# Attention in batches of four key tiles, and another order of the first tiles of the layer norm

### What is the reference?

```python
xn = layernorm(x)                                   # x: 8 x 2048 x 1024
q, k, v = xn @ Wq.T, xn @ Wk.T, xn @ Wv.T           # 16 heads of 64
w = sigmoid(q @ k.T / 8)
attn = (w / (w.sum(-1, keepdims=True) + 1e-6)) @ v
x = x + attn @ Wo.T + ffn(xn)                       # ffn: three cycles of a coupling net
```

### Which lines change?

A group's 16 key tiles go in four batches of four. The ring of sigmoids has eight places instead of six (the two new ones are the output's tiles, which are used only after the attention); the three PSUM buffers of the scores stay. In the layer norm, tiles 0 and 1 get their scales alone, tiles 2 and 3 together, the later ones in fours as before. The loads go in the order: tile 0, first half of the values' weights, tile 1, second half, tiles 2 and 3. TensorE makes the first tile's values before the second tile's transposes, and VectorE and ScalarE follow in their orders.

```diff
-BATCHES = [3, 3, 3, 3, 2, 2]
+BATCHES = [4] * 4
+LN_GROUPS = [(0, 1), (1, 2), (2, 4), (4, 8), (8, 12), (12, 16)]
...
-        sig = [C[:, 12288 + r * 1024: 13312 + r * 1024] for r in range(4)] + [w[:, :] for w in wblk]
+        sig = [C[:, 12288 + r * 1024: 13312 + r * 1024] for r in range(4)]
+        sig += [w[:, :] for w in wblk] + outt
...
-            for t in range(4):
-                sp.dma_start(x_sb[t], x_tile(t)).then_inc(x_in[t], 16)
-                if t == 0:
+            for i in range(2):
+                sp.dma_start(x_sb[i], x_tile(i)).then_inc(x_in[i], 16)
+                if i == 0:
                     sp.dma_start(ident[:, :], ident_s.ap()).then_inc(ident_in, 16)
-            for i in range(2):
                 sp.dma_start(wv_st[0][:, i * 2048:(i + 1) * 2048].rearrange("p (k o) -> p k o", k=4),
                              v_cols(i)).then_inc(wv_in[i], 16)
+            for t in range(2, 4):
+                sp.dma_start(x_sb[t], x_tile(t)).then_inc(x_in[t], 16)
...
             transposes(0)
+            values(0, 0)
             transposes(1)
-            for t in range(NTT):
+            for t in range(1, NTT):
+                if t + 1 < NTT:
+                    transposes(t + 1)
                 values(0, t)
-                if t + 2 < NTT:
-                    transposes(t + 2)
...
-            for t in range(4):
-                stats(t)
+            stats(0)
             scales(0)
             value_weights(0)
             low_half(0)
+            stats(1)
+            scales(1)
             value_weights(1)
-            for t in range(4, NTT):
-                stats(t)
-                if t % 4 == 3:
-                    scales(t // 4)
-                if t > 4:
-                    low_half(t - 4)
-            for t in range(NTT - 4, NTT):
+            stats(2)
+            stats(3)
+            scales(2)
+            for t in range(1, NTT):
                 low_half(t)
-                if t < NTT - 2:
+                if t < NTT - 4 and t % 4 in (1, 2):
+
+                    g0 = t + 3 if t % 4 == 1 else t + 4
+                    stats(g0)
+                    stats(g0 + 1)
+                    if t % 4 == 2:
+                        scales(ln_group(g0))
+                if t in (NTT - 4, NTT - 3):
                     value_weights(t - (NTT - 4) + 2)
...
             normal(0)
             value_weights(0)
+            high_half(0)
+            deviations(1)
             normal(1)
-            high_half(0)
             value_weights(1)
             for t in range(NTT):
                 if t + 2 < NTT:
-                    if t % 4 == 2:
-                        deviations((t + 2) // 4)
+                    if t + 2 == LN_GROUPS[ln_group(t + 2)][0]:
+                        deviations(ln_group(t + 2))
                     normal(t + 2)
...
-                if i >= 6:
-                    act.wait_ge(av_done, i - 5)
-                    act.wait_ge(asum_done, sums_upto(i - 6))
-                act.activation(sig[i % 6], ps[i % 3][:, :], AF.Sigmoid, scale=0.125).then_inc(sig_done, 1)
+                if i >= 8:
+                    act.wait_ge(av_done, i - 7)
+                    act.wait_ge(asum_done, sums_upto(i - 8))
+                act.activation(sig[i % 8], ps[i % 3][:, :], AF.Sigmoid, scale=0.125).then_inc(sig_done, 1)
```

More of the change, by code:

```diff
@@ L253, in sums_upto, with ln_group @@
             return (i // NKT) * 15 + max(i % NKT, 1)
+        def ln_group(t):
+            return [t < hi for _, hi in LN_GROUPS].index(True)
         def x_tile(t):
@@ L640, in value_step @@
                 kt, n, pair = i % NKT, i // NKT, i // 64
-                v, w = v_sb[pair % 2], sig[i % 6]
+                v, w = v_sb[pair % 2], sig[i % 8]
                 pe.wait_ge(sig_done, i + 1)
@@ L716, in stats @@
             def stats(t):
-                g, r = t // 4, t % 4
+                g, r = ln_group(t), t % 4
                 dve.wait_ge(x_in[t % 8], 16 * (t // 8 + 1))
@@ L723, in stats @@
                 dve.wait_ge(bn_done, 2 * (t + 1))
-                if g > 0 and r == 0:
+                if t == LN_GROUPS[g][0] and g > 0:
                     dve.wait_ge(lnv, 7 * g)
@@ L728, in scales @@
             def scales(g):
-                gs = slice(4 * g, 4 * g + 4)
-                dve.wait_ge(ag_done, 4 * (g + 1))
-                dve.tensor_scalar(ve, mvv[:, :, 1], LN_EPS, None, ALU.add).then_inc(lnv, 1)
+                lo, hi = LN_GROUPS[g]
+                gs, m = slice(lo, hi), slice(lo % 4, lo % 4 + hi - lo)
+                dve.wait_ge(ag_done, hi)
+                dve.tensor_scalar(ve[:, m], mvv[:, m, 1], LN_EPS, None, ALU.add).then_inc(lnv, 1)
                 dve.wait_ge(std_done, g + 1)
-                dve.reciprocal(r0, std).then_inc(lnv, 1)
+                dve.reciprocal(r0[:, m], std[:, m]).then_inc(lnv, 1)
                 dve.wait_ge(lnv, 7 * g + 2)
-                dve.tensor_tensor(lt, r0, r0, ALU.mult).then_inc(lnv, 1)
+                dve.tensor_tensor(lt[:, m], r0[:, m], r0[:, m], ALU.mult).then_inc(lnv, 1)
                 dve.wait_ge(lnv, 7 * g + 3)
-                dve.tensor_tensor(lt, lt, ve, ALU.mult).then_inc(lnv, 1)
+                dve.tensor_tensor(lt[:, m], lt[:, m], ve[:, m], ALU.mult).then_inc(lnv, 1)
                 dve.wait_ge(lnv, 7 * g + 4)
-                dve.tensor_scalar(lt, lt, -0.5, 1.5, ALU.mult, ALU.add).then_inc(lnv, 1)
+                dve.tensor_scalar(lt[:, m], lt[:, m], -0.5, 1.5, ALU.mult, ALU.add).then_inc(lnv, 1)
                 dve.wait_ge(lnv, 7 * g + 5)
-                dve.tensor_tensor(rstd[:, gs], r0, lt, ALU.mult).then_inc(lnv, 1)
+                dve.tensor_tensor(rstd[:, gs], r0[:, m], lt[:, m], ALU.mult).then_inc(lnv, 1)
                 dve.wait_ge(lnv, 7 * g + 6)
-                dve.scalar_tensor_tensor(nmr[:, gs], mvv[:, :, 0], -1.0, rstd[:, gs],
+                dve.scalar_tensor_tensor(nmr[:, gs], mvv[:, m, 0], -1.0, rstd[:, gs],
                                          ALU.mult, ALU.mult).then_inc(lnv, 1)
@@ L1078, in _ @@
                             dve.wait_ge(den_done, n - 1)
-                        dve.scalar_tensor_tensor(acc, sig[(i - 1) % 6], ATT_EPS / 128.0, sig[i % 6],
+                        dve.scalar_tensor_tensor(acc, sig[(i - 1) % 8], ATT_EPS / 128.0, sig[i % 8],
                                                  ALU.add, ALU.add).then_inc(asum_done, 1)
@@ L1082, in _ @@
                         dve.wait_ge(asum_done, n * 15 + kt - 1)
-                        dve.tensor_tensor(acc, acc, sig[i % 6], ALU.add).then_inc(asum_done, 1)
+                        dve.tensor_tensor(acc, acc, sig[i % 8], ALU.add).then_inc(asum_done, 1)
                     if kt == 3 and n > 0:
@@ L1111, in normal @@
                 act.wait_ge(x_in[t % 8], 16 * (t // 8 + 1))
-                act.wait_ge(lnv, 7 * (t // 4 + 1))
+                act.wait_ge(lnv, 7 * (ln_group(t) + 1))
                 if t >= 2:
@@ L1125, in deviations @@
             def deviations(g):
+                lo, hi = LN_GROUPS[g]
+                m = slice(lo % 4, lo % 4 + hi - lo)
                 act.wait_ge(lnv, 7 * g + 1)
-                act.activation(std, ve, AF.Sqrt).then_inc(std_done, 1)
+                act.activation(std[:, m], ve[:, m], AF.Sqrt).then_inc(std_done, 1)
             def value_weights(i):
```

### What did one profiled run look like?

The page is one execution under the profiler, slowest core; times in us unless marked ns, Lnnn a source line. Parts: engine busy times, 40 slices in busy tenths (PEclk is TensorE's granted clock), DMA queues, the critical chain, the costliest instruction groups (busy, mean ns, idle before and its releaser), DMA issues.

```text
span 2214.4 us, 38369 instructions; the slowest of 8 cores (2184.3 to 2214.4 us)
## 1 busy us (share of the span) xinstructions
PE 2167.2 (98%) x13940; PEld 1141.3 (52%) x13940; DVE 1305.6 (59%) x1537; ACT 958.8 (43%) x1508; POOL 36.9 (2%) x19
## 2 busy tenths in 40 slices
PE   6999999999999999999999999999999999999999
PEld 3444557687777777777874333333333333333444
DVE  5420452635354444444436999988888888888322
ACT  3421112434343443434435665565666566665111
POOL 2300000000000000000000000000000000000000
PEclk9889999999999999999999999999999999999999
DMA  8141330101010101000041020201010102000332
GB/s 244 66 148 53 98 84 6 38 17 35 6 44 6 35 8 42 16 25 15 16 134 29 20 77 20 58 1 58 1 58 1 58 1 77 1 1 1 95 95 95
DMA packets 72694, 104.25 MB, mean 47 GB/s; under 512 B 3776, under 2 KB 54080, under 8 KB 70464
## 3 DMA queue, kind: packets, MB, share of 16 engines
q1 hardware_dynamic: 72512, 101.80, 15.3%
HBM read 68.24 MB, written 33.55 MB: 46 GB/s over the span
## 4 chain that ended last, share of the span: by engine, by line
PE 86%; DVE 9%; issue 3%; ACT 1%; DMA 0%; DVEq 0%; SPq 0%; ACTq 0%
PE accp L645 16%; DVE slotA L1083 5%; PE sc L468 5%; PE sc L470 5%; PE sc L469 5%; PE sc L630 4%; PE sc L502 4%; PE sc L503 4%; PE sc L504 4%; PE sc L634 4%; PE sc L632 4%; PE sc L702 3%; PE sc L704 2%; PE sc L706 2%; PE sc L572 2%
## 5 line engine op out<-in xcount | busy, mean ns | idle before, releaser
L1299 ACT ACTIVATE slotC<-sc 128x1024 f32<-128x1024 f32 x342 | 336.1, 1024 | 215.3 <-PE sc L635 188.7
L1083 DVE TENSOR_TENSOR slotA<-slotA,slotC 128x1024 f32<-128x1024 f32 x300 | 367.3, 1224 | 32.5 <-ACT slotC L1299 3.4
L645 PE MATMUL accp<-slotC 128*64 128x512 f32 x684 | 327.9, 602 | 0.0
L647 PE MATMUL accp<-slotC 128*64 128x512 f32 x684 | 327.9, 602 | 0.0
L914 DVE TENSOR_TENSOR slotB<-slotB 128x512 f16<-128x512 f32 x168 | 115.7, 689 | 237.0 <-ACT slotB L1231 236.5
L1299 ACT ACTIVATE wblk<-sc 128x1024 f32<-128x1024 f32 x170 | 168.5, 1025 | 107.3 <-PE sc L635 93.6
L630 PE MATMUL sc<-slotC 64*128 64x512 f16 x512 | 195.1, 381 | 1.9 <-ACT co L1283 1.0
L631 PE MATMUL sc<-slotC 64*128 64x512 f16 x512 | 195.2, 381 | 0.0
L468 PE MATMUL sc<-slotA,slotB 128*128 128x512 f16 x512 | 194.9, 381 | 0.0
L469 PE MATMUL sc<-slotA,slotB 128*128 128x512 f16 x512 | 194.8, 380 | 0.0
L470 PE MATMUL sc<-slotA,slotB 128*128 128x512 f16 x512 | 194.8, 380 | 0.0
(11 more groups left out here) (213 smaller groups left out, 4530.0 us busy)
## 6 DMA issues: line engine op xcount, KB each, us to landing
qk_d<-slotB SPq DMA_DIRECT2D x64, 256.0 KB, 3.2
slotC<-qk_d SPq DMA_DIRECT2D x16, 1024.0 KB, 8.3
slotB<-x SPq DMA_DIRECT2D x16, 512.0 KB, 7.9
v_d<-slotB SPq DMA_DIRECT2D x32, 256.0 KB, 2.4
slotC<-v_d SPq DMA_DIRECT2D x8, 1024.0 KB, 13.5
slotA<-x SPq DMA_DIRECT2D x16, 512.0 KB, 5.1
out<-slotA SPq DMA_DIRECT2D x16, 512.0 KB, 3.7
slotB<-w SPq DMA_DIRECT2D x9, 512.0 KB, 7.1
```

The lines of the kernel that those rows point to most:

```text
L645: pe.matmul(acc_b[0:64, :], v[:, kt * 128: kt * 128 + 64], w[:, 0:512], start=(kt == 0), stop=(kt == NKT - 1))
L647: pe.matmul(acc_b[64:128, :], v[:, kt * 128 + 64: kt * 128 + 128], w[:, 512:1024], start=(kt == 0), stop=(kt == NKT - 1)).then_inc(av_done, 1)
L1083: dve.tensor_tensor(acc, acc, sig[i % 6], ALU.add).then_inc(asum_done, 1)
L1299: act.activation(sig[i % 6], ps[i % 3][:, :], AF.Sigmoid, scale=0.125).then_inc(sig_done, 1)
```

### How long did it take before?

| | |
|---|---|
| times of three runs, us | 2195.09, 2288.48, 2484.51 |
| the profiled execution, us | 2216.01 |
| its span on the slowest core (core 3), us | 2214.4 |
| spans of the other seven cores, us | 2184.3 to 2214.3 |
| PE busy | 2167.2 us (98%) |
| DVE busy | 1305.6 us (59%) |
| ACT busy | 958.8 us (43%) |

### Faster or slower?

Slower: a run takes 1.4% more time than it did.

The changed kernel is slower: the ratio to the kernel before is 1.0145, 95% interval 1.0091 to 1.0200. In some executions of either kernel cores of one die ran at a lower granted clock and took longer: those without such cores took 2220.66 and 2220.84 us after and 2195.09 and 2195.99 us before, 25 us or 1.15% apart, and the ratio is larger because it counts one of 2244.95 us that had two such cores.

The account below looks back on a forecast made before the run. The prediction took TensorE to set the pace in the attention. Its terms, -17 us, +32 us and +3 us, summed to +18 us on about 2197 us undisturbed, giving 2215 us, range 2180 to 2260.

Parts of the forecast that it names:

- The saved changes between scores and values: Attention on TensorE: four batches a group instead of six remove 64 of 192 changes between scores and values, -17 us.
- The wait of the fourth score: Attention: each batch's fourth score waits for the first sigmoid to empty its buffer, 0.25 us in 128 batches, +32 us.
- The ring of eight: Attention: the longer ring of sigmoids gives nothing, since TensorE shows no wait for it.
- The start: First tiles: tile one comes earlier, but its product awaits weights and tiles 2 and 3 get scales later; +3 us taken.
- The strongest way to the other side: Attention: the sigmoid's release reaches TensorE earlier than read, so no stall, only the -17 us are left: 2183 us.

### Why the forecast had the way right and the sizes too small

By its ratio the change made the kernel 1.45% slower (0.9 to 2.0%), and the main cause is the attention: with batches of four, the fourth score of each batch waits until the sigmoid of the first has emptied one of the three PSUM buffers. This costs 0.26 us in each of 128 batches. With the first sigmoid of every batch halved in columns, and nothing else changed, the fourth score started 1.96 us into the batch instead of 2.21, the period of a group fell from 27.02 to 25.99 us, and the attention from 874.7 to 847.0 us. The attention's part of the change alone made the kernel slower by 19.5 us (0.9%, 0.6 to 1.2%); the change with the old batches put back was 6 us slower (by its ratio 0.5%, 0.1 to 0.9%). Together that is the 25 us that lie between 2220.7 and 2195.5 us (1.15%). What failed in the forecast of +18 us is the size of two terms: the start, and the end of the attention, which it left out.

- *The saved changes between scores and values* (forecast -17 us): right. With the wait away, a group of four batches took 25.99 us against 26.49 us of six, 0.50 us, or 16 us in 32 groups, which is 0.25 us for each of the two batches saved (forecast 0.26). In the first eight groups VectorE would have kept it from coming in full: the run with the halved sigmoid took 26.75 us a group there.
- *The wait of the fourth score* (forecast +32 us): right in place and size. The forecast put the fourth score 2.2 us into its batch (start of the sigmoid, its duration and the way back to TensorE), and 2.21 us was measured. In full groups it is 1.03 us a group, 33 us in all. The page PSUM — Partial Sum Buffer of the Trainium skill states under Terms that PSUM has eight banks of 2 KiB a partition. By that the three score buffers take two banks each and the two accumulators the rest, so the ring had no place for a fourth buffer; no run here tried to make one.
- *The end of the attention* (not in the forecast): +2 us. TensorE waits 5.2 us instead of 3.0 for VectorE's last sums. In the last group the denominators of the group before, behind the second batch of scores, came 4.4 us later than in the kernel before, and VectorE needed the same 23.64 us from there to its last reciprocal. The attention so came to +19 us where the forecast had +15 us.
- *The ring of eight* (forecast: no effect): right. With the ring kept and the old batches put back the attention took 853.7 to 857.5 us, against 854.8 to 856.3 us before.
- *The start* (forecast "0 to +5 us, +3 us taken"): this term was mis-sized. It is 6.7 us (204.3 to 211.0 us until queries and keys start on core 5; 6.6 to 7.7 us on six cores). The forecast named two waits (the first tile's product for the second half of the weights, and the later scales of tiles 2 and 3), but booked them as an estimate instead of following the engines' orders step by step. The first wait is there, 4.84 us long, but with the weights' second half moved ahead of the second tile's scales it was gone, and only 1 to 3 us came back. The second one sets the pace: a tile's high half stands in ScalarE's order behind the next tile's normalisation, and so behind scales that used to be done with the first ones. This puts the second tile's product 4.9 us later (35.51 us instead of 30.63 us), and the fourth, eighth and twelfth tiles lose 1.9 us more in the same way. No run undid this order, so its share is read from the rows and not shown by an experiment.
- *The strongest way to the other side* (the release reaches TensorE before the fourth score needs it, 2183 us) didn't happen. The run with the halved sigmoid shows a kernel without this wait: its execution took 2192.6 us. It lies above the 2183 us because the start costs 4 us more than was taken, and because the attention lost only 9 of the 17 us, with VectorE's pace in the first eight groups and the longer end in the way.

The forecast of 2215 us lies 6 us under the measured 2220.7 us: the attention brought 4 us more than forecast and the start 4 us more, and 2 us go off again, most of them because the 2197 us that the forecast started from were 1.5 us too high. The forecast had a change within 2% as the likeliest; the measured one is within it, though the interval of the ratio reaches 2.0%.

### What carries over to other kernels?

In a batch longer than its ring of buffers, one step meets its own batch's first buffer again. It waits if the way round (here 2.2 us from the first score to the release) is longer than the steps in between (here 1.95 us), and a saving per batch has to be set against that wait per batch before anything else. Where matmul records overlap, such a wait may show in no idle time; read it from the starts of equal steps, or from the period of an instruction that comes once a round. Splitting a shared step at the start into smaller ones moves the first tile ahead, but each engine goes through its own list in order: follow each list to the second and third tile before counting a gain, and don't take the longest gap for the cause: the gap of 4.84 us could go without the second tile's product coming back to its old time.

### What did the runs show of the hardware?

TensorE's clock fell in the gap that the change opened at the start. On core 5, the stretches from 21.0 to 26.2 us and from 26.2 to 30.6 us (us in the stretch, busy of each engine, granted clock, DMA share, GB/s):

```profile
21.00:26.20 5.20, 0.36 (x3) 0.07 (x2) 2.93 (x2) 2.17 (x2) 2.35 (x1) 0.79 0.88 290
26.20:30.60 4.40, 4.40 (x11) 1.59 (x12) 3.09 (x9) 0.20 (x1) 0.00 (x0) 0.50 1.00 322
```

TensorE stood still for 4.84 us, and the matmuls after it ran at a granted clock of 0.50, the lower of its two levels (1.2 GHz): 0.43 us from start to start instead of 0.215 us. In the 4.4 us it did the work of 2.2 us, so on TensorE the gap cost 2.2 us beyond its own length. The second tile's product didn't lose by this, since its high half came from ScalarE later than TensorE was ready for it. The page TensorE: Matmul & The Clock Gate of the Trainium skill states under "What's actually happening" that the throttled level is the default and that activity releases it; this stretch agrees, with 0.50 after the gap and 1.00 from 36 to 60 us. In the kernel before, TensorE had no gap there and the clock stood at 1.00 from 26 to 60 us.

The granted clock of the very first product doesn't fit its pace: from 16.96 to 20.38 us its matmuls also started 0.43 us apart, while the view gives 1.00 for 16.6 to 21.0 us. No run here explains this, so for that product the starts are the safer reading.
